# A graph network kernel: 160 instead of 200 edge columns scattered, transposes of x moved into the ranking, attention weights read from PSUM

## The diff under test

Of each five edge columns two instead of every second are scattered (160 against 200), and the other 240 are spread. In `prepare`, seven of the fourteen transpose units are issued ahead of the rank steps, between matmuls that wait for VectorE, and seven in the first seven steps; the rank steps write into two tiles in turn, which one maximum joins at the end. In the attention pass ScalarE writes the exponentials of the weights a second time, into a PSUM bank, and `mix` reads them there; the sums have five banks instead of six.

```diff
@@ -38,6 +38,8 @@
 TROWS = BLOCKS * P
 TCODE = 4096
 SLOTS8 = 8
+SCATTERED = [c for c in range(COLS) if c % 5 in (1, 3)]
+SPREAD = [c for c in range(COLS) if c not in SCATTERED]
 BOTH = 32 + BLOCKS
 UNITS = [(g, k) for g in range(-(-BLOCKS // 4)) for k in range(CH // P)]
 ACCW = CH + 2 * HEADS
@@ -155,6 +157,7 @@
         self.incl, self.offset_i, self.offsets = sb("incl", [BOTH, COLS]), sb("offset_i", [BOTH, COLS], INT32), sb("offsets", [BOTH, COLS], FP16)
         self.n_i, self.n, self.first, self.first_edge = sb("n_i", [BOTH, 1], INT32), sb("n", [BOTH, 1]), sb("first", [BOTH, 1]), sb("first_edge", [BOTH, 1])
         self.starts = sb("starts", [32, CHUNKS + EXTRA])
+        self.odd = sb("odd", [P, CPAD])
 
     def buffers(self, nc, ctx, name, slots=STEP):
 
@@ -251,7 +254,8 @@
         step(v.tensor_scalar(ti, S.code_i[:, :], 2047, None, ALU.bitwise_and))
         v.tensor_copy(hi, tj)
         v.tensor_copy(lo, ti)
-        step(v.memset(T.pos[:, :], -1.0))
+        v.memset(T.pos[:, :], -1.0)
+        step(v.memset(T.odd[:, :], -1.0))
 
     def column_offsets(self, v, S, step, totaled, counted, first_known, started, offset_made, p_tot, p_first):
 
@@ -475,7 +479,7 @@
     x_in = [sem(f"z_x_in{g}") for g in range(-(-BLOCKS // 4))]
     shaped, hot_made, totaled, counted, first_known, started, offset_made, blocks_known, prefixed, taken = (
         sem("z_" + n) for n in ("shaped", "hot_made", "totaled", "counted", "first_known", "started", "offset_made", "blocks_known", "prefixed", "taken"))
-    LATE = BLOCKS - len(UNITS)
+    LATE = 4
     with ExitStack() as ctx:
         nil = ctx.enter_context(nc.sbuf_tensor("nil", [P, CHUNKS], INT32))
         E.counters(nc, ctx, "z_")
@@ -552,13 +556,15 @@
                 v.tensor_scalar(E.block_of[:, :], p_block[:, 0:CHUNKS + EXTRA], -1.0, None, ALU.add)
                 for b in range(BLOCKS):
                     v.wait_ge(prefixed, b + 1)
-                    if b:
-                        v.wait_ge(taken, b)
-                    v.copy_predicated(E.pos[:, 0:COLS], E.hot[:, b, :].bitcast(mybir.dt.uint16), banks[b % 2][:, 0:COLS]).then_inc(taken, 1)
-                    if b >= LATE:
+                    if b >= 2:
+                        v.wait_ge(taken, b - 1)
+                    places = (E.pos, E.odd)[b % 2]
+                    v.copy_predicated(places[:, 0:COLS], E.hot[:, b, :].bitcast(mybir.dt.uint16), banks[b % 2][:, 0:COLS]).then_inc(taken, 1)
+                    if 0 <= b - LATE < len(UNITS):
                         N.take_stats(v, b - LATE)
+                N.join(v)
                 v.wait_ge(taken, BLOCKS)
-                N.join(v)
+                step(v.tensor_tensor(E.pos[:, 0:COLS], E.pos[:, 0:COLS], E.odd[:, 0:COLS], ALU.max))
                 N.center(v, step)
                 E.place_of(v, S, step)
                 N.scale_and_bias(v, step)
@@ -570,8 +576,17 @@
                     pe.wait_ge(hot_made, b + 1)
                     ins = pe.matmul(p_tot[0:BOTH, 0:COLS], E.unit[:, BLOCKS - 1 - b:BLOCKS - 1 - b + BOTH], E.hot[:, b, :], start=(b == 0), stop=(b == BLOCKS - 1))
                 ins.then_inc(totaled, 1)
+
+                def turn(unit):
+                    if UNITS[unit][1] == 0:
+                        pe.wait_ge(x_in[UNITS[unit][0]], 16)
+                    N.turn(pe, S, unit)
+                for unit in range(0, 4):
+                    turn(unit)
                 pe.wait_ge(counted, 1)
                 pe.matmul(p_first[0:BOTH, 0:1], E.tri[0:BLOCKS, 0:BOTH], E.n[0:BLOCKS, :], start=True, stop=True).then_inc(first_known, 1)
+                for unit in range(4, 7):
+                    turn(unit)
                 pe.wait_ge(offset_made, 1)
                 pe.wait_ge(started, 1)
                 pe.matmul(p_block[:, 0:CHUNKS + EXTRA], S.ones[0:BLOCKS, :], E.starts[0:BLOCKS, :], start=True, stop=True).then_inc(blocks_known, 1)
@@ -580,10 +595,8 @@
                         pe.wait_ge(taken, b - 1)
                     pe.matmul(banks[b % 2][:, 0:COLS], E.above_h[:, :], E.hot[:, b, :], start=True, stop=False)
                     pe.matmul(banks[b % 2][:, 0:COLS], E.pick[0:BOTH, b:b + 1].to_broadcast([BOTH, P]), E.offsets[:, :], start=False, stop=True).then_inc(prefixed, 1)
-                    if b >= LATE:
-                        if UNITS[b - LATE][1] == 0:
-                            pe.wait_ge(x_in[UNITS[b - LATE][0]], 16)
-                        N.turn(pe, S, b - LATE)
+                    if b + 7 < len(UNITS):
+                        turn(b + 7)
                 N.over_groups(pe, S)
 
 
@@ -999,7 +1012,7 @@
                     sp.wait_ge(out, (b + 1) * NQ)
                     sp.dma_start(out_rows[b * P:(b + 1) * P, :, :], y[b % U][:, :].rearrange("p (t c) -> p t c", t=TYPES)).then_inc(stored[b % U], 16)
                 if move:
-                    sp.wait_ge(scattered, 16 * (COLS // 2))
+                    sp.wait_ge(scattered, 16 * len(SCATTERED))
                     sp.dma_start(scattered_i[:, :], sorted_codes.rearrange("(p c) a -> p (c a)", c=CHUNKS)).then_inc(brought, 16)
                     sp.wait_ge(brought, 16)
                 for u in range(U):
@@ -1008,7 +1021,7 @@
             if move:
                 @block.gpsimd
                 def _(pool):
-                    for c in range(1, COLS, 2):
+                    for c in SCATTERED:
                         pool.indirect_dma_start(sorted_codes, bass.IndirectOffsetOnAxis(ap=S.dest[0:ROWS, c:c + 1], axis=0),
                                                 S.code_i[0:ROWS, c:c + 1], None).then_inc(scattered, 16)
 
@@ -1027,8 +1040,10 @@
                         act.wait_ge(stored[b % U], 16 * (b // U))
                     for q, (a, n) in enumerate(QUARTS):
                         if move:
-                            for m in range((b * STEP + q * PART) // 2, (b * STEP + (q + 1) * PART) // 2):
-                                E.scale_column(act, m, m % SLOTS8, 2 * m)
+                            for c in range(b * STEP + q * PART, b * STEP + (q + 1) * PART):
+                                if c in SPREAD:
+                                    m = SPREAD.index(c)
+                                    E.scale_column(act, m, m % SLOTS8, c)
                         act.wait_ge(made, b * NQ + (q + 1))
                         act.copy(y[b % U][:, a:a + n], p_y[q][:, 0:n]).then_inc(out, 1)
 
@@ -1053,9 +1068,10 @@
                             for c in range(b * STEP + q * PART, b * STEP + (q + 1) * PART):
                                 pe.wait_ge(marked, c + 1)
                                 pe.matmul(p_bins[:, 0:BINS], nodes[:, c % STEP, :], bins[:, c % STEP, 0:BINS], start=False, stop=False).then_inc(binned, 1)
-                                if c % 2 == 0:
-                                    pe.wait_ge(E.scaled, c // 2 + 1)
-                                    E.move_column(pe, c // 2 % SLOTS8).then_inc(E.moved, 1)
+                                if c in SPREAD:
+                                    m = SPREAD.index(c)
+                                    pe.wait_ge(E.scaled, m + 1)
+                                    E.move_column(pe, m % SLOTS8).then_inc(E.moved, 1)
                 if move:
                     pe.matmul(p_bins[:, 0:BINS], S.zeros[:, 0:P], S.zeros[:, 0:BINS], start=False, stop=True)
                     E.open_sums(pe, S, False).then_inc(E.moved, 1)
@@ -1068,11 +1084,12 @@
                             v.wait_ge(binned, c - STEP + 1)
                         v.tensor_scalar(nodes[:, c % STEP, :], S.col_h[:, 0:P], S.key_lane[:, c:c + 1], None, ALU.is_equal)
                         v.tensor_scalar(bins[:, c % STEP, :], S.col_h[:, 0:BINS + 1], S.key_bin[:, c:c + 1], None, ALU.is_equal).then_inc(marked, 1)
-                        if c % 2 == 0:
-                            if c // 2 >= SLOTS8:
-                                v.wait_ge(E.moved, c // 2 - SLOTS8 + 1)
-                            E.spread_column(v, S, c, c // 2 % SLOTS8).then_inc(E.spread, 1)
-                    v.wait_ge(E.moved, COLS // 2 + 1)
+                        if c in SPREAD:
+                            m = SPREAD.index(c)
+                            if m >= SLOTS8:
+                                v.wait_ge(E.moved, m - SLOTS8 + 1)
+                            E.spread_column(v, S, c, m % SLOTS8).then_inc(E.spread, 1)
+                    v.wait_ge(E.moved, len(SPREAD) + 1)
                     step = Chain(v, E.own)
                     v.tensor_copy(counts[:, :, :], p_bins[:, 0:BINS].rearrange("p (b t) -> p b t", t=TYPES))
                     E.decode(v, S, step, conv_decode(S, E), (scattered_i, brought))
@@ -1247,7 +1264,7 @@
 PARTS = 3
 SLOTS = PARTS * G16
 SELF = CH + HEADS
-BANKS = 6
+BANKS = 5
 MIX = 2
 
 
@@ -1434,7 +1451,8 @@
         low = sb("low", [P, G16, 2 * HEADS])
         old = sb("old", [1, HEADS])
         banks = [pb(f"bank{n}") for n in range(BANKS)]
-        p_scores, p_t = pb("p_scores"), pb("p_chain")
```

(8 more changed lines are left out.)

## The program it belongs to

```python
def graph_conv(x, row, col, etype, W):
    idx = row * 7 + etype
    s = segment_sum(x[col], idx, N * 7)
    cnt = segment_sum(ones, idx, N * 7)
    return (s / maximum(cnt, 1.0)[:, None]).reshape(N, 7 * C) @ W

# block 1: x = layernorm(x + (graph_conv(silu(gn2(graph_conv(silu(gn1(x)))))) + x))

def _gat_conv(x, src, dst, W, a_src, a_dst, b, heads, out_c):
    h = (x @ W).reshape(n, heads, out_c)
    s = einsum('nhc,hc->nh', h, a_src)
    d = einsum('nhc,hc->nh', h, a_dst)
    e = leaky_relu(s[src] + d[dst], 0.2)
    e = exp(e - segment_max(e, dst, n)[dst])
    alpha = e / (segment_sum(e, dst, n)[dst] + 1e-16)
    return segment_sum(h[src] * alpha[:, :, None], dst, n) + b

# block 2 (self loops added to the edges):
# h = relu(_gat_conv(x, ..., heads=8)); x = layernorm(x + _gat_conv(h, ..., heads=1))
```

## The kernel as it stood

| what | value |
| --- | --- |
| median of 3 runs | 3085.55 us (3083.38 to 3094.91) |
| the profiled execution | 3089.93 us, span 3088.2 us, granted TensorE clock 0.81 |
| PE / DVE / ACT / POOL busy | 2281.3 (74%) / 2200.4 (71%) / 1325.5 (43%) / 1919.9 us (62%) |
| scatters of the first feature stage, L1012 | 200, 239.4 us busy |
| gathers of the two attention passes, L1448 | 832, 847.8 us busy |
| multiply by the weights, L1486 | 416, 283.6 us busy, mean 682 ns |
| VectorE (L1507) waiting for gathered rows | 142.1 us, 37 times |
| 1850 to 2250 us (first attention pass) | PE 337.33, DVE 283.87, ACT 232.55, POOL 307.43 us busy of 400; clock 0.79 |

### One profiled run, no edit

One profiled execution on the slowest core, in us unless ns is written; L12 is line 12 of the kernel. 1 busy time (PEld: TensorE's weight loads), 2 busy tenths in 40 slices (PEclk: granted clock), 3 DMA queues, 4 the chain that ended last, 5 costly groups with the idle time before them and its releaser, 6 DMA issues. The chain is left out here.

```text
span 3088.2 us, 44663 instructions
## 1 busy us (share of the span) xinstructions
PE 2281.3 (74%) x9522; PEld 1442.7 (47%) x9522; DVE 2200.4 (71%) x6906; ACT 1325.5 (43%) x3162; POOL 1919.9 (62%) x1881
## 2 busy tenths in 40 slices
PE   6999256676668978777873588888883688888870
PEld 3555134443344543333331465566652466665650
DVE  7999168877766758888886366677767367776767
ACT  2676140000004355555553556556531655655621
POOL 1777677777760047777771277777761577777731
PEclk6999667888878999999996767878776677777775
DMA  2333133333343433333332344444440444444431
GB/s 76 95 88 97 28 86 104 105 105 104 105 99 119 151 118 103 104 103 103 103 103 23 110 125 127 123 132 131 133 82 17 140 123 130 129 121 130 122 52 43
DMA packets 158723, 316.02 MB, mean 102 GB/s; under 512 B 35721, under 2 KB 98674, under 8 KB 158578
## 3 DMA queue, kind: packets, MB, share of 16 engines
q0 software_dynamic: 86272, 221.95, 28.2%
q1 hardware_dynamic: 70538, 90.60, 8.6%
q10 hardware_dynamic: 1768, 1.83, 0.2%
HBM read 257.77 MB, written 56.25 MB: 102 GB/s over the span
## 5 line engine op out<-in xcount | busy, mean ns | idle before, releaser
L1448 POOL DMA_INDIRECT g_p_rows<-node_table,by_dst_take x832 | 847.8, 1019 | 433.2 <-issue 245.2
L852 POOL DMA_INDIRECT a_rows<-feature_table,by_src_take x832 | 800.9, 963 | 456.0 <-issue 232.7
L908 PE MATMUL a_bank<-a_rows,a_hots 128*128 128x256 f32 x1664 | 584.6, 455 | 197.3 <-DMA a_rows<-feature_table,by_src_take 110.3
L1652 PE MATMUL g_p_bank<-g_p_rows,g_p_hots 128*128 128x272 f32 x1664 | 658.3, 543 | 58.3 <-DVE g_p_rows L1486 37.3
L1477 DVE TENSOR_TENSOR acc<-acc,g_p_bank 128x272 f32 x832 | 358.6, 431 | 224.8 <-PE g_p_bank L1652 157.2
L908 PEld LDWEIGHTS a_bank<-a_rows,a_hots 128*128 128x128 f32 x1664 | 299.3, 214 | 440.4 <-issue 216.4
L1652 PEld LDWEIGHTS g_p_bank<-g_p_rows,g_p_hots 128*128 128x128 f32 x1664 | 394.4, 257 | 203.0 <-DVE acc L1477 88.1
L626 DVE TENSOR_TENSOR acc<-acc,a_bank 128x256 f32 x832 | 346.5, 416 | 96.3 <-PE a_bank L908 73.9
L603 DVE TENSOR_SCALAR a_hots<-col,by_src_local,weight 128x128 f32<-128x128 f32 x848 | 294.1, 349 | 98.9 <-PE a_bank L908 78.9
L1049 PE MATMUL f_py<-w_sb,f_ht 128*128 128x512 f32 (+1 forms) x800 | 324.6, 549 | 6.8 <-ACT f_ht L1019 6.8
L1012 POOL DMA_INDIRECT sorted_codes<-code_i,dest x200 | 239.4, 1197 | 137.6 <-issue 137.6
(11 more groups left out here) (377 smaller groups left out, 3351.8 us busy)
## 6 DMA issues: line engine op xcount, KB each, us to landing
feature_table<-f_y SPq DMA_DIRECT2D x50, 896.0 KB, 4.3
g_p_lists<-local_rows SPq DMA_DIRECT2D x52, 512.0 KB, 4.0
a_rows<-feature_table,by_src_take POOLq DMA_INDIRECT x832, 2.8
g_p_rows<-node_table,by_dst_take POOLq DMA_INDIRECT x832
node_table<-g_h SPq DMA_DIRECT2D x10, 660.0 KB, 3.4
w_sb<-in_L_gnn_conv_w SPq DMA_DIRECT2D x4, 896.0 KB, 8.7
sorted_codes<-code_i,dest POOLq DMA_INDIRECT x200
out<-x_sb SPq DMA_DIRECT2D x4, 640.0 KB
```

What stands on the lines that cost most here:

```text
L852: pool.indirect_dma_start(rows[:, c % RING, :], None, table, bass.IndirectOffsetOnAxis(ap=E.take[:, c:c + 1], axis=0)).then_inc(arrived[c ...
L908: pe.matmul(banks[u % len(banks)][:, 0:CH], hot[:, u % PAIR, :], rows[:, u, :], start=True, stop=True).then_inc(done, 1)
L1448: pool.indirect_dma_start(rows[:, c % SLOTS, 0:HROW], None, node_table, bass.IndirectOffsetOnAxis(ap=E.take[:, c:c + 1], axis=0)).then_inc ...
L1652: pe.matmul(banks[c % BANKS][:, 0:ACCW], hot[:, c % SLOTS, :], rows[:, c % SLOTS, :], start=True, stop=True).then_inc(summed, 1)
```

## Measured

| kernel | median of the runs, us | range |
| --- | --- | --- |
| before (4 runs) | 3086.64 | 3083.38 to 3094.91 |
| changed (4 runs) | 2986.67 | 2983.91 to 2988.39 |

The profiled execution of the changed kernel took 2988.16 us, with a span of 2986.4 us and a granted clock of 0.826 (before: 0.812).

A forecast was written before the change was run, and what follows sets the result against it. Scatters were taken to bound the first feature stage and GpSimd's gathers to pace the attention passes. 3085.6 - 37 - 2 - 50 = 2996.6 us, named as 3000 because TensorE may hold part back; range 2968 to 3035.

The forecast's parts named there:

- The multiply delayed GpSimd: Attention passes: gathers begun during VectorE's multiply of two SBUF operands run long; weights in PSUM save 50 of 61 us.
- The scatters bounded the first feature stage: First feature stage: GpSimd's last scatter sets its end; scattering 160 columns instead of 200 saves 37 us.
- The ranking: Ranking: earlier transposes fill idle time, but steps with a transpose and the statistics still take their turns; 2 us saved.
- What I set aside for TensorE: Attention passes: TensorE, busy 337 of 400 us at a 0.79 clock, may hold back gain; forecast 3000 instead of 2996.6 us.
- the sum of 2996.6: Whole kernel: 3085.6 us less savings of 37 (first feature stage), 2 (ranking) and 50 (attention passes).
- The three terms: Predicted savings: 37 us in the first feature stage, 2 us in the ranking, 50 us in the two attention passes.
- The strongest way to be slower: Attention passes: multiply from PSUM takes 0.9 instead of 0.68 us, on the path; 3139 us. Chance of slower: 0.03.

## Afterwards

### Why the prediction was right

**The multiply delayed GpSimd: right, and the main cause.** I expected that gathers begun while VectorE multiplies two SBUF operands are held up, and that 50 us of the two attention passes would go with the weights in PSUM. Moving that one operand out of SBUF is the main cause of the measured gain, some 56 of the 100 us: with the second copy of the weights in an SBUF tile of its own and nothing else altered, the kernel took 3046.59 instead of 2986.67 us, and the mean gather 1021 instead of 948 ns; put alone on the kernel before, the PSUM copy took it from 3086.74 to 3025.15 us and made the two passes 56.6 us shorter (in its profile the rest lies ahead of them, at a higher clock). The term was a little small: the two passes became 55.7 us shorter, since of the 58.7 us by which GpSimd's gathers shrank nearly all lay on the path. Within a pass GpSimd pauses for little but the 0.30 us between gathers, and the next sixteen chunks of rows are what VectorE waits for.

How a collision costs is read off the timeline of the kernel before:

```profile
2008.74 0.44 DVE L1477 TENSOR_TENSOR acc<-acc,g_p_bank 128x272 f32 x1
2008.79 0.94 POOL L1448 DMA_INDIRECT g_p_rows<-node_table,by_dst_take  x1 [0.30 <-issue]
...
2011.04 0.66 DVE L1486 TENSOR_TENSOR g_p_rows<-g_p_rows 128x512 f32<-128x512 f32 x1
...
2011.28 1.24 POOL L1448 DMA_INDIRECT g_p_rows<-node_table,by_dst_take  x1 [0.30 <-issue]
```

The multiply had 2011.70 - 2011.28 = 0.42 us to go when the gather began, and the gather was 1.24 - 0.95 = 0.29 us longer. Another, begun 0.10 us into a multiply of 0.68 us, had 0.58 us of it ahead and was 0.46 us longer. Both times the delay is the rest of the multiply less 0.13 us, so that the gather seems to need what the multiply holds 0.13 us after its start. The trace as a whole bears this out: 183 of the 832 gathers began with 0.15 us or more of a multiply ahead, and for nine in ten of them the delay over 946 ns was that rest less 0.12 to 0.13 us. The gather begun at 2008.79 had 0.39 us of an add ahead of it, whose second operand is in PSUM, and was not delayed; nor was any of the 198 that began so in such an add. That is a lock held to the end of an instruction, not a shared rate. It went one way: the 266 multiplies that began inside a gather took 680 ns in the mean, the others 685. The Trainium skill states the condition on the page "SBUF — State Buffer", section "Who interferes with whom": a VectorE instruction with two SBUF inputs contends with a GpSimd instruction that reads SBUF, and one with at most one SBUF input, outside the two-port modes, does not. The runs agree with both halves (1021 against 948 ns in the mean), if a gather is counted as an instruction that reads SBUF, where its row numbers lie.

**The scatters bounded the first feature stage: right, 3 us too small.** I expected the feature stage to wait for GpSimd's last scatter, and 37 us to go with 160 columns scattered instead of 200. The stage from its start to the use of the scattered list fell from 317.4 to 277.5 us, 39.9 less, and with 200 columns scattered again in the changed kernel it was 317.4 us and the kernel 3023.78 us. What I mis-sized was the price of a column that is spread instead: I took VectorE's 0.40 us from start to start, 16 us for 40 columns, and rounded up to an end at 343. From the stage's start to TensorE's end it was 260.5 us before and 273.6 after, 13.1 us or 0.33 us a column. The list was used at 337.93 us, not 345; 4.8 of these 7 us are the earlier start of the stage, the rest is this term. The summed busy times of VectorE's two instructions (299 + 361 ns) would have given 26 us, since they overlap; the distance between starts came much nearer.

**The ranking: too small at the lower clock, and not to be seen in the kernel's time.** I expected 2 us, because a rank step with a transpose and the statistics would still take their turns. They did: such a step took 1.82 us from one predicated copy to the next in both kernels. But the changed kernel has five of these intervals where there were eleven, and its steps with statistics and no transpose took 1.07 to 1.18 us, against 0.89 for a step with neither. With both profiles at a granted clock of 0.50 the stage behind the ranking began 4.8 us earlier. What I mis-sized is the worth of the transposes moved ahead; which share the two tiles in turn have in it, no run tells. Alone on the kernel before, this part gave a ratio of 0.9993 (0.9978 to 1.0008), which holds both 2 and 4.8 us and also nothing.

**What I set aside for TensorE was not needed.** I raised the sum of 2996.6 to 3000 us because TensorE was busy 337 of 400 us in a pass. In the changed kernel the granted clock from 1900 to 2200 us was 0.80, against 0.79, with more work done in it (1149 against 1084 matmuls), and the matmuls of the sums took 526 against 543 ns in the mean. Nor did five banks, the extra exponential or its wait cost what can be seen: with all three kept and the multiply reading the row tile, the passes were within 2.7 us of before.

The three terms were too small by 2.9, 2.8 and 5.7 us, all to the same side, which is about the 10 us by which 2986.67 lies under the sum; no two errors offset each other.

The strongest way to be slower, a multiply of 0.9 us from PSUM, did not come: it took 0.677 us against 0.682.

### What to carry to other kernels

Where GpSimd sets the pace with gathers or scatters, compare the mean with the median of its instructions; a mean well above the median (1019 against 946 ns) says that something holds a part of them up, and the timeline shows which VectorE instruction runs as the long ones begin. Moving one operand of that instruction to PSUM can be worth more than making either instruction shorter, even at the price of a bank and of a second small exponential. When one work is split between two engines, price the share to be moved by the distance between starts on the engine that takes it, and stop where the two ends meet. Here the ends are 312.7 us for the scatters and 334.0 for TensorE, so that too many columns were moved: at 1.57 us for a scattered column and 0.33 for a spread one, the ends would meet with 21.3 / 1.9 = 11 columns fewer moved and the stage some 3.7 us shorter, an estimate that no run tests.

### What the runs showed that was not expected

In the first feature stage it is VectorE that is held up. Its one-hot comparisons read one fp16 tensor in SBUF and take 0.25 us; but some take twice that and end together with the scatter that GpSimd is on. The timelines of the changed kernel, GpSimd first, then VectorE:

```profile
306.91 1.18 POOL L1025 DMA_INDIRECT sorted_codes<-code_i,dest  x1 [3.68 <-issue]
```

```profile
307.05 0.32 DVE L302 TENSOR_SCALAR f_chunks<-col_h,s_chunk 128x416 f16<-128x416 f16 x1
307.29 0.24 DVE L1085 TENSOR_SCALAR f_nodes<-col_h,key_lane 128x128 f16<-128x128 f16 x1
307.45 0.64 DVE L1086 TENSOR_SCALAR f_bins<-col_h,key_bin 128x176 f16<-128x176 f16 x1
```

The first two ran inside the scatter undisturbed; the third ended at 308.09 us, the moment the scatter did. Two later scatters (ends 309.64 and 311.19) show the same with comparisons that end at 309.66 and 311.19. Over the stage, 210 of the 244 comparisons that took over 0.40 us ended within 0.06 us of a scatter's end. What this costs the stage was not measured: VectorE was busy 96.61 of the 100 us from 200 to 300, and TensorE's weight loads waited for these comparisons 14.6 us in all. Whether it is the same lock taken the other way round was not tried.

The clock from 24 to 55 us was not the same in all profiles of the same code: 0.50 or 0.72 over the old ranking, which moved the stage behind it by 7.5 us (65.21 against 57.67), and 0.50 or 0.61 over the new one (60.44 against 58.61 and 57.72 us). A difference of a few microseconds in this kernel can only be read from profiles whose clock agrees there.
